# A graph and FFN network: the dense layer's last tile in halves, integer steps on ScalarE, two more unread products

**Trace summary.** The page is one execution under the profiler, slowest core; times in us unless marked ns, Lnnn a source line. Parts: engine busy times, 40 slices in busy tenths (PEclk is TensorE's granted clock), DMA queues, the critical chain, the costliest instruction groups (busy, mean ns, idle before and its releaser), DMA issues. The chain is left out here.

```text
span 868.1 us, 13326 instructions
## 1 busy us (share of the span) xinstructions
PE 774.6 (89%) x4049; PEld 586.1 (68%) x4050; DVE 600.9 (69%) x1197; ACT 314.2 (36%) x496; POOL 180.5 (21%) x185
## 2 busy tenths in 40 slices
PE   3888788889999999999999999999999499998397
PEld 1444344357776777867686878877777399898275
DVE  8999989872457668494667442557998765948664
ACT  0999889421123212122156545220000131334210
POOL 0244334313322303230210020002444000400000
PEclk9999998999999999999989999999999799999599
DMA  1455555453300000000120014030000001000033
GB/s 40 86 83 102 118 101 82 64 146 92 114 1 0 0 0 0 0 1 0 51 98 0 1 37 182 1 145 1 0 0 0 1 17 58 1 2 1 1 117 118
DMA packets 24168, 40.42 MB, mean 47 GB/s; under 512 B 7532, under 2 KB 14281, under 8 KB 24127
## 3 DMA queue, kind: packets, MB, share of 16 engines
q1 hardware_dynamic: 19105, 26.17, 8.9%
q0 software_dynamic: 3072, 8.39, 7.2%
q10 hardware_dynamic: 1950, 5.33, 1.9%
HBM read 23.18 MB, written 8.33 MB: 36 GB/s over the span
## 5 line engine op out<-in xcount | busy, mean ns | idle before, releaser
L847 PE MATMUL B<-right,left 125*128 (+2 forms) x417 | 91.4, 357 | 20.1 <-DVE right L518 11.5
L394 POOL DMA_DIRECT2D totals<-block_out x64 | 56.3, 1028 | 113.0 <-DMA totals<-block_out 68.1
L847 PEld LDWEIGHTS B<-right,left 125*128 (+1 forms) x417 | 37.7, 100 | 57.7 <-issue 26.4
L518 DVE TENSOR_SCALAR right<-iota_h,record 125x1250 f16 (+1 forms) x139 | 75.3, 542 | 0.0
L611 DVE TENSOR_TENSOR X<-Y,X 125x512 f32 (+1 forms) x20 | 13.8, 691 | 77.1 <-PE Y L940 75.9
L940 PE MATMUL Y<-WT_high,xT_high 128*125 128x512 f32 x160 | 65.9, 412 | 0.0
L940 PE MATMUL Y<-WT_low,xT_high 128*125 128x512 f32 x160 | 63.0, 394 | 0.0
L940 PE MATMUL Y<-WT_high,xT_low 128*125 128x512 f32 x160 | 62.9, 393 | 0.0
L366 POOL TENSOR_TENSOR rstd<-veps,mhalf 125x2 f32<-125x2 f32 x20 | 19.8, 992 | 199.6 <-DVE veps L581 199.5
L847 PE MATMUL B<-right_odd,left_odd 125*128 125x512 bf16 (+1 forms) x192 | 41.1, 350 | 12.8 <-ACT block_out L1138 10.9
L1131 ACT ACTIVATE counts<-B 32x1250 f32<-32x1250 f32 x32 | 38.6, 1207 | 10.8 <-PE B L871 5.6
(11 more groups left out here) (291 smaller groups left out, 2022.3 us busy)
## 6 DMA issues: line engine op xcount, KB each, us to landing
totals<-block_out POOLq DMA_DIRECT2D x64, 128.0 KB, 4.1
out<-X SPq DMA_DIRECT2D x20, 250.0 KB
w1raw<-in_L_gnn_W SPq DMA_DIRECT2D x4, 1024.0 KB, 9.4
ct_dram<-ct_stage ACTq DMA_DIRECT2D x10, 312.5 KB
X<-in_x SPq DMA_DIRECT2D x6, 500.0 KB
X<-in_x ACTq DMA_DIRECT2D x4, 500.0 KB
CT<-ct_dram SPq DMA_DIRECT2D x2, 937.5 KB
GU<-in_L_ffn_w_gate SPq DMA_DIRECT2D x1, 1536.0 KB, 6.7
```

What stands on the lines that cost most here:

```text
L394: pool.dma_start(totals[lanes, par], block_out[32 * part - 32:32 * part, q], accum_op=ALU.add).then_inc(added_up[par][q], 16)
L518: return dve.tensor_scalar(right[odd][:, slot, :].rearrange("p a d -> p (a d)"), iota_h[0:P, 0:N], record[:, bass.ds(t, 1), 1:2].rearrange ...
L847: ins = pe.matmul(out[:, at:at + size], lhs, right[odd][:, slot, at:at + size].rearrange("p a d -> p (a d)"), start=start, stop=stop)
```

**Old kernel.**

| what | value |
|---|---|
| median of three runs | 870.28 us |
| the profiled execution's own time | 869.93 us |
| its span | 868.1 us |
| TensorE busy | 774.6 us (89%) |
| VectorE busy | 600.9 us (69%) |
| ScalarE busy | 314.2 us (36%) |
| last dense product of the second GNN ends | 675.26 us |
| largest magnitude of the last tile is known | 681.81 us |
| first gate product of the FFN starts | 693.91 us |
| TensorE's waits for VectorE's integers, 683 to 780 us | 6.3 us in 3 waits, the longest 4.0 us |

**Reference program.**

```python
x = x + _L0_gnn_ref(_layernorm(x), edge_weight, L0_gnn_bias, edge_index)      # x: 1250 x 1024, sparse 1024 x 1024 weights
x = x + _L0_ffn_ref(_layernorm(x)[None], ...)[0]    # encoder 1024->256->64, top-2 of 8 experts 64->128->64, decoder 64->256->1024
x = x + _L1_gnn_ref(_layernorm(x), edge_index, W, b)       # relu(A_norm @ (x @ W) + b), 21250 edges
x = x + _L1_ffn_ref(_layernorm(x)[None], w_gate, w_up, w_down)[0]

def _layernorm(x, axis=-1, eps=1e-05):
    m = jnp.mean(x, axis=axis, keepdims=True)
    v = jnp.var(x, axis=axis, keepdims=True)
    return (x - m) / jnp.sqrt(v + eps)

def act_qdq(x):      # 16 bits, one scale for the whole tensor
    qmax = 2.0 ** (ACT_BITS - 1) - 1.0
    scale = jnp.maximum(jnp.max(jnp.abs(x)) / qmax, 1e-12)
    return jnp.clip(jnp.round(x / scale), -qmax - 1.0, qmax) * scale

# _L1_ffn_ref: w_gate, w_up are 384 x 1024, w_down is 1024 x 384, dequantised from 4 bits in blocks of 32
x = act_qdq(x)
up = act_qdq(x @ lpbq_dequant(w_up).T)
gate = act_qdq(x @ lpbq_dequant(w_gate).T)
sig = fixed_qdq_u16(jax.nn.sigmoid(gate))
gate = act_qdq(gate * sig)
o = act_qdq(gate * up)
return o @ lpbq_dequant(w_down).T
```

**Patch.** Three things change. In layer 0, `keep_busy(p, 1)` is called at two more places, ahead of the routing's last product and behind it, for the last pair alone. In the second GNN the last tile is worked in halves of 512 columns; its largest magnitude comes from the maximum and minimum of each half, normalised afterwards as four numbers per row. In the FFN, ScalarE does the multiply and add for the second tile of the first pair and for both tiles of the second pair, VectorE adds the magic number to both tiles in one instruction, and the order of VectorE's and ScalarE's work around these steps is another. A semaphore, `q_scaled`, is added.

```diff
--- before.py
+++ after.py
@@ -1029,12 +1029,14 @@
                     ins.then_inc(f_ready, 1)
                 if n is not None:
                     gnn(n, 1, range(6, KD))
+                keep_busy(p, 1)
                 left_bank(p, 2)
                 f = use(p, 7)
                 for s in range(2):
                     ins = pe.matmul(f[0:P, EX * s:EX * s + EX], routT[:, P * s:P * s + P], rW2s[:, :],
                                     start=True, stop=True)
                 ins.then_inc(f_ready, 1)
+                keep_busy(p, 1)
                 left_bank(p, 5)
                 left_bank(p, 6)
                 for s in range(2):
@@ -1389,6 +1391,7 @@
         rstd = sb(nc, ctx, "rstd5", [P, 2])
         nmean = sb(nc, ctx, "nmean5", [P, 2])
         mhalf = sb(nc, ctx, "mhalf5", [P, 2])
+        extremes = sb(nc, ctx, "extremes", [P, 4])
         A = [psum(nc, ctx, f"A{i}", [128, 3 * 512]) for i in range(2)]
         Z = [psum(nc, ctx, f"Z{i}", [128, 512]) for i in range(2)] + [A[0][:, 0:512], A[0][:, 512:1024]]
         w1_in = sems(nc, ctx, *(f"w1_in{n}" for n in range(KD // 2)))
@@ -1634,12 +1637,43 @@
             for k in range(FREED + 1, KD):
                 low_weights(k)
             step = Steps(dve, steps, 0)
+
+            def last_tile():
+
+
+                i, s = TILES - 1, 1
+                t = tile_of(X, i)
+                for half in range(2):
+                    part, at = 2 * s + half, slice(512 * half, 512 * half + 512)
+                    dve.wait_ge(z_ready, 4 * LAST + part + 1)
+                    dve.scalar_tensor_tensor(z[:, s, at], Z[part][0:P, :], dinv[:, i:i + 1], biasr[:, at], ALU.mult, ALU.add
+                                             ).then_inc(z_free, 1)
+                    dve.wait_ge(z_free, 4 * LAST + part + 1 + 4)
+                    step(dve.scalar_tensor_tensor(t[:, at], z[:, s, at], 0.0, t[:, at], ALU.max, ALU.add))
+                    ins = dve.bn_stats(stats[:, s, half], t[:, at])
+                    if half == 0:
+                        dve.tensor_reduce(extremes[:, 0:1], t[:, at], AX.X, ALU.max)
+                        dve.tensor_reduce(extremes[:, 1:2], t[:, at], AX.X, ALU.min)
+                    else:
+                        step(ins)
+                dve.wait_ge(pool_steps, 2 * i - 2)
+                step(dve.bn_aggr(mv[:, s], stats[:, s].rearrange("p a b -> p (a b)")))
+                dve.tensor_scalar(veps[:, s:s + 1], mv[:, s, 1:2], EPS, None, ALU.add).then_inc(var_ready, 1)
+                dve.tensor_reduce(extremes[:, 2:3], t[:, at], AX.X, ALU.max)
+                step(dve.tensor_reduce(extremes[:, 3:4], t[:, at], AX.X, ALU.min))
+                dve.wait_ge(rstd_ready, i + 1)
+                step(dve.tensor_scalar(extremes[:, :], extremes[:, :], mv[:, s, 0:1], rstd[:, s:s + 1], ALU.subtract, ALU.mult))
+                step(dve.tensor_reduce(largest[0:P, i:i + 1], extremes[:, :], AX.X, ALU.max, apply_absolute_value=True))
+
             dve.wait_ge(bias_in, 16)
             dve.wait_ge(zeroed, 2)
             dve.wait_ge(agg_done, WHOLE + 3)
             for g in range(PAIRS):
                 for s in range(2):
                     i = 2 * g + s
+                    if i == TILES - 1:
+                        last_tile()
+                        continue
                     m = CHUNKS_OF.get((g, s))
                     t = tile_of(X, i)
                     dense(g, s)
...
@@ -1783,19 +1817,20 @@
                     dve.tensor_tensor(low, TQ[j % 2][:, 0:2 * PAIR], high.bitcast(F32), ALU.subtract
                                       ).then_inc(tq_done, 1)
 
-            def integers(g, columns=slice(0, D)):
+            def integers(g, columns=slice(0, D), by_act=0):
 
 
                 if g > 0:
                     dve.wait_ge(tq_ready, Q_FILLS * g)
-                for s in range(2):
+                for s in range(2 - (by_act > 0) - (g == 1)):
                     ins = dve.tensor_scalar(q[:, s, columns], tile_of(X, 2 * g + s)[:, columns],
                                             coef[:, 0, 2 * g + s:2 * g + s + 1],
                                             coef[:, 1, 2 * g + s:2 * g + s + 1], ALU.mult, ALU.add)
-                q_step(ins)
-                for s in range(2):
-                    ins = dve.tensor_scalar(q[:, s, columns], q[:, s, columns], MAGIC, None, ALU.add)
-                q_step(ins)
+                if g != 1:
+                    q_step(ins)
+                if by_act:
+                    dve.wait_ge(q_scaled, by_act)
+                q_step(dve.tensor_scalar(q[:, :, columns], q[:, :, columns], MAGIC, None, ALU.add))
                 dve.tensor_scalar(q[:, :, columns], q[:, :, columns], -MAGIC, 32767.0, ALU.add, ALU.min
                                   ).then_inc(q_ready, 1)
 
@@ -1821,15 +1856,15 @@
                 ins = dve.tensor_scalar(coef[:, k], c[:, :], sc[0:P, 8:9], None, ALU.mult)
             ins.then_inc(coef_ready, 1)
             dve.wait_ge(coef_ready, 1)
-            integers(0, slice(0, D // 2))
+            integers(0, slice(0, D // 2), 1)
             low_weights(range(0, 1))
+            integers(0, slice(D // 2, D), 2)
             low_pair(0, (0, 1))
-            integers(0, slice(D // 2, D))
             low_weights(range(1, 2))
             low_pair(0, (2, 3))
-            low_weights(range(2, 6))
-            integers(1)
-            low_weights(range(6, 8))
+            low_weights(range(2, 4))
+            integers(1, by_act=4)
+            low_weights(range(4, 8))
             low_pair(1, (0, 1))
             low_weights(range(8, W_FILLS))
             low_pair(1, (2, 3))
@@ -1974,10 +2009,21 @@
 
                 return act.activation(out, value, ACT.Identity, scale=factor, bias=magic[:, 0:1])
 
-            for fill in range(4):
+            def first_step(i, columns):
+
+                act.activation(q[:, i % 2, columns], tile_of(X, i)[:, columns], ACT.Identity, scale=coef[:, 0, i:i + 1],
+                               bias=coef[:, 1, i:i + 1]).then_inc(q_scaled, 1)
+
+            for fill in range(2):
                 high_weights(fill)
             act.wait_ge(coef_ready, 1)
+            first_step(1, slice(0, D // 2))
+            first_step(1, slice(D // 2, D))
+            for fill in range(2, 4):
+                high_weights(fill)
             evacuate(0, range(Q_FILLS))
+            first_step(2, slice(0, D))
+            first_step(3, slice(0, D))
             for g in range(FIRST):
                 if g == 0:
                     for fill in range(4, 8):
```

More of the change, by code:

```diff
@@ L1709, in quantised_ffn @@
          g2_magic, g2_ready, o_scaled, oq_ready, o_ready, o_done, stored, q_steps,
-         coef_ready, measured, found) = sems(
+         coef_ready, measured, found, q_scaled) = sems(
             nc, ctx, "wd_in", "steps6", "spread_ready", "magic_set", "q_ready", "w_ready6", "w_high", "w_done",
@@ L1713, in quantised_ffn @@
             "h_done", "g_scaled", "g_ready", "sigmoid_done", "s_ready", "gated", "g2_magic", "g2_ready",
-            "o_scaled", "oq_ready", "o_ready", "o_done", "stored", "q_steps", "coef_ready", "measured", "found")
+            "o_scaled", "oq_ready", "o_ready", "o_done", "stored", "q_steps", "coef_ready", "measured", "found", "q_scaled")
         quant = Dequantise(nc, ctx, "wd_quant", KD * QI // 32)
```

**Outcome.** New time over old: 0.9968, so close to no change.

The changed kernel takes 867.0 us, the median of 12 runs (865.75 to 868.88), against 870.06 us for the kernel before (12 runs). The ratio is 0.9968, with a 95% interval of 0.9953 to 0.9984: a third of a per cent faster, where the forecast was 0.7%. The profiled execution took 866.28 us with a span of 864.4 us, 3.7 us shorter than before.

What follows compares the result with a forecast made beforehand. TensorE bounds most of the span, but a VectorE chain sets the time in the three touched stretches. 870.3 - 0.4 - 3.7 - 2.7 = 863.5 us with the clock held, 866.7 without; forecast 864.3, range 861.0 to 868.3.

Steps and rivals of the forecast that it cites:

- the band within 0.5%: Whole kernel: a time within 0.5% of the kernel before, chance 0.35, beside 0.60 for faster and 0.05 for slower.
- The step that failed: Last pair's routing: two unread products, delaying about 0.5 us, gain about 2.7 us if they hold the clock, else lose 0.5.
- The condition: Last pair's routing: the unread products hold the clock, which fell from 0.98 to 0.50 at 448 us; chance 55 in 100.
- The FFN part: Start of the quantised FFN: products start about 1.6 us earlier, a wait of some 2.2 us goes; together minus 3.7 us.
- The last tile: Second GNN, last tile in halves: two of four reductions lie under the wait for rstd; 7.35 us against 7.75, minus 0.4.
- The way to end slower: Clock not held, ScalarE's queued weight copies make TensorE wait as long as for integers, late first half added: about 872 us.

**Why the prediction was wrong about the size of the gain.**

The forecast was 864.3 us with a range of 861.0 to 868.3, and the time of 867.0 us lies in it. The direction was right; the gain of 3.1 us (0.3%) is about half of the 6 us forecast, in the band within 0.5% to which the forecast gave a chance of 0.35. That it is not smaller still is in part luck: 1.56 us of it is a fall of the clock in the FFN that went away and that the forecast had not counted.

**The main cause of the measured outcome is the FFN's integer steps.** Alone in the kernel before they gave 865.17 us against 870.37, ratio 0.9947 (0.9929 to 0.9965), and took 5.7 us out of the trace between the input's scale and the first down product. The whole change stands at 0.9968 (0.9953 to 0.9984). In the traces the two unread products gave part of the gain back; the times agree with that, but their intervals overlap.

**The step that failed: the two more unread products, if they held the clock up in the last pair's routing, were to gain about 2.7 us.** The condition came true: the granted clock stayed at 1.00 where it had been 0.50, and the experts' second products took 3.60 us (3.7 forecast) instead of 6.95. The gain did not follow. The forecast took TensorE's earlier end for an earlier end of the layer. The result of the next product, the one with `c2sW`, is copied out of PSUM by ScalarE, whose queue held six int16 conversions (7.06 us), eight scalings (3.17 us) and a copy ahead of it until 460.94 us, so that 3.3 us became 1.1. Then TensorE idled 2.03 us, the clock fell to 0.50 and the decoder products took 10.17 us instead of 7.13. From the fourth pair's product with `c2sW` to the first product behind the decoder, the changed kernel's trace is 1.82 us longer than before instead of 2.7 us shorter. With the two products alone the kernel took 871.18 us against 870.37 (ratio 1.0011, 0.9993 to 1.0029): 2.7 us of gain would be a ratio of 0.9969. With four more unread products in the idle stretch, the decoder products were back at 7.13 us: the idle stretch was the cause of the fall. The kernel was then at 865.7 us, ratio 0.9946 (0.9926 to 0.9966), but the clock fell at the start of the second GNN's section instead. From the same starting point to the last dense product of the second GNN, four traces without the two products took 253.37 to 253.51 us, and three with them 253.84 (idle stretch filled), 253.88 (the products alone) and 255.24 us (the changed kernel). So in no trace did they gain.

That ScalarE takes its instructions strictly in order is stated in the Trainium skill, page "TensorE: Matmul & The Clock Gate", section "Architectural detail: the array is 16× 32×32, not 1× 128×128"; the trace agrees, as the copy out of PSUM, whose input was ready by 458.7 us, began at 460.94 us, right behind the work ahead of it.

**The FFN part was right in its mechanism and too small in its size.** Forecast were 3.7 us between the scale and the second pair's transposes (1.6 us from an earlier start of the products and some 2.2 us of a wait), and 3.52 us came: that stretch went from 22.55 to 19.03 us. The wait of TensorE for the second pair's integers is gone; it was worth 1.9 us, not 2.2. The first gate product (693.98 us before; the 693.91 of the table ahead is the start of its weight load) came 1.0 us earlier, counted from the scale, not 1.6. The transposes of the first pair's second half were to come 1.8 us earlier and came 1.0 us earlier (9.04 us behind the scale instead of 10.05), as in the new order of VectorE's work they wait for its low part of the first half (`qT_low`), which ends at 693.11 us, 0.6 us behind the integers. Luck made up for it: the first 24 gate products took 3.53 us instead of 4.09, as more of them ran at full clock (3.24 to 3.61 us in the four traces with the new integer steps, 4.01 to 4.37 in the three with the old), which the forecast had not counted. The forecast also gives 1 us per half pair and 1.46 us for the second pair as VectorE's time for scaling and adding the magic number; in the trace of the kernel before that is the scaling alone, and the adding takes another 0.77 and 1.31 us. Left out of the sum altogether was a fall of the clock 50 us later, where the forecast called TensorE nearly gapless: in the kernel before, 108 products behind an idle gap of 1.75 us took 14.15 us, in the changed kernel 12.59. Filling that gap in the kernel before with 14 unread products brought them to 12.60 us; the ratio of 0.9989 (0.9974 to 1.0003) fits, but does not show a gain by itself. Why the clock falls behind 1.75 us and not behind the changed kernel's 1.69 us stays open. A chain of waits shows such a group only as long; that it could be shorter shows in its mean per product, 131 ns against 117 (14.15 and 12.59 us over 108), and already in the kernel before, where 96 such products took 11.15 us, 116 ns each.

**The last tile gave 0.11 us, not 0.4.** From VectorE's first step on the tile to the tile's largest magnitude it is 7.63 us against 7.74, where the forecast had 7.35 against 7.75; from the last dense product to the scale, 7.38 us against 7.49. The forecast put two of the four reductions of 512 columns under the wait for GpSimd's rstd, the reciprocal of the row's deviation. They overran it: rstd was there at 682.60 us, and VectorE was at the second of them until 683.15. From the step that GpSimd waits for (`veps`) to the normalisation it takes 1.38 us, where the kernel before took 0.84. And a step in halves costs more than the whole: the relu and add takes 0.69 us on 512 columns, twice that is 0.16 us more than the 1.22 us on 1024. The Trainium skill, page "VectorE: DVE Perf Modes", section "The TRN2 errata — SBUF-src ops pay a fixed extra latency per instruction", names a fixed cost per instruction; the trace agrees in these durations. Two reductions that do not depend on each other started 0.59 us apart (678.15 and 678.74 us), though each is listed with 0.67 or 0.68 us, so not all of that cost adds up.

**The way to end slower did not come about.** It needed ScalarE's weight copies, queued behind the new scaling steps, to hold TensorE up as long as the integers had. From the second pair's transposes on, the chain of the changed kernel runs on TensorE alone up to 742 us.

**What to carry to other kernels.**

Before counting on an engine to finish earlier, look at what the engine that takes its result is doing at that time, in the order of its own queue: if it is busy until later, the gain shrinks to what the queue allows, and TensorE gets a new idle gap that can cost more than was won. Unread products that hold the clock have to reach up to the next real product; put in one gap they may only move the fall to the next, and here even the filled gap gained nothing over the two stretches together. And when work is moved off the critical path, look further down for groups of equal products with a longer mean than elsewhere: their clock can change sides with the new timing.

**What the runs showed of the hardware.**

In the windows read here the granted clock was either 1.00 or 0.50, with values between them only in windows that a change falls into (0.56 from 461 to 462 us in the changed kernel). That TensorE's clock has just these two levels, 2.4 and 1.2 GHz, is also stated in the Trainium skill, page "TensorE: Matmul & The Clock Gate", section "What's actually happening"; the windows agree, with 1.00 from 448 to 450 us and 0.50 from 462 to 464 us in the changed kernel.

Idle gaps of nearly the same length did and did not drop it. Behind 1.75 us it fell in the kernel before near 757 us, and behind 1.76 us with the products alone; behind 1.69 us it did not, in the changed kernel and the three others with the new integer steps. At the start of the second GNN, TensorE idles 1.74 or 1.75 us in nearly every trace; the clock stayed at 1.00 there in the kernel before, in the changed one, with the products alone, with the FFN part alone and with the late gap filled. It fell in the changed kernel without the two products (clock 0.51 from 522 to 524 us, gap 1.75 us) and in the one with the wait for ScalarE filled (0.55 from 518 to 520 us, gap 1.88 us). In these two the stretch from the first early product to the last dense one took 206.93 and 207.06 us, against 205.36 in the kernel before. What decides it was not settled here. Also the length of a fall varied between executions with the same instructions around it: the decoder products took 10.17 and 8.83 us behind a wait of 2.03 and 2.04 us, and the experts' second products took 6.95, 6.47, 6.07 and 6.48 us in the four traces in which the clock fell there.

The stages ahead of the change vary more than the change is worth: the fourth pair's c2sW product started at 421.49 us before and 421.58 after, but at 426.16 us in the trace without the two products. That is why the stretches here are measured between points of one trace, and why the cost of the two products, 0.4 to 1.9 us by the traces, does not stand out of the times.
